# Second linear attention: GpSimd holds a group's last three decay products back until DVE has scaled the next keys

## The chip, the cores and the metric

The kernel runs on one core of one Trainium2 chip. The metric is the device time of one execution in microseconds (us); lower is better. The engines are PE (TensorE, matrix products), DVE (VectorE), ACT (ScalarE), POOL (GpSimd) and SP (SyncE, which issues most transfers). Each runs its own stream of instructions in order and waits for the others by semaphores.

## What is computed

The program is a small language-model tower of four layers over 32 sequences of 128 tokens, width 256. The change lies in the attention part of the third layer (called L2), a linear attention of 16 heads of width 16:

```
q, k, v = proj(Wq), proj(Wk), proj(Wv)
k = k / max(norm(k), 1e-12);  k_bar = k.mean(-1)
gamma = sigmoid(W_gamma * k_bar + b_gamma)
lam   = sigmoid(W_lambda * k_bar + b_lambda)
rho   = (1 - lam) * gamma
S_t = rho_t * S_(t-1) + (1 - rho_t) * outer(v_t, k_t)
y_t = q_t . S_t
out = y @ Wo.T
```

The kernel does not step through time. For each sequence and head it forms the 128x128 table of products of decays (DVE, a scan along a row), multiplies it by the products of queries and values, and multiplies the result by the keys, which were scaled by (1 - rho) / norm.

## The kernel before

The 32 sequences are taken in eight groups, n = 0 to 7, of four sequences ("tiles" b = 0 to 3). The orders of all engines are written out by hand in functions called `linear`; groups 0 to 5 run in a loop that holds two groups, 6 and 7 are written out behind it. While group n is worked on, its keys having been made earlier, the gates and scaled keys of group n + 1 are made, and the raw keys of group n + 2.

For one tile b the steps are: PE fills four banks `x{b}_r` with decays (L2297) and four banks `a{b}_r` with the products of queries and values (L2284). DVE scans the four x banks into `DD` (L1694, input in PSUM and a constant in SBUF) and makes the product for r = 0 itself (L1698). ACT copies the other three a banks into `PM` (L1082), and POOL multiplies them in place: three "decay products" `PM * DD`, both in SBUF, at L770 in `decayed(st, g, b)`. Each counts up the semaphore `products2`. PE then makes the tile's output `y{b}` (L2313) in `outputs2`, which waits for `products2`.

`PM` and `DD` hold two tiles, one in each half, so a tile's products must be done before DVE scans the tile after the next.

PE's order for a group is: decays and queries 1, projection of the group before, y0, decays and queries 2, y1, decays and queries 3, q and v of group n + 1 (L284, 16 matmuls with 512 columns), the rows of decays of group n + 1 (`rt`, L2323), y2, decays and queries 0 of group n + 1, transposes and keys of group n + 2 (L264, L284), y3.

DVE's order is: decays 1, residual (L278), decays 2, layer-norm statistics of group n + 2 (L239 to L245), decays 3, then for group n + 1 `key_gates` (L1658 sums keys; L1660, L1666 to L1669 are small operations on 128x64 with SBUF inputs), `ln_apply` of group n + 2 (L250), `key_rows` (L1673 to L1678, whose last one lets PE do L2323), `scaled_keys` (L1681 and two L1686, whose last counts up `keys_ready`), decays 0, and the norms of the keys of group n + 2 (L1653, L1654). ACT makes the sigmoid of the gates (L1070) between L1669 and L1673, after it has copied q (L1065).

POOL's order, L771 on, is: two key norms by a power (L761) of group n + 1, `decayed` 1, the other two key norms, `decayed` 2, the reciprocal root for the layer norm (L256), `decayed` 3, `decayed` 0. `decayed` 3 are the three products that the change holds back.

What stands in the program behind `decayed` 3 are only `decayed` 0 and, in the next turn, the key norms.

Of the kernel before, what the change touches and what calls it, by code (L numbers as in the profile page):

```python
# [125 lines left out]
def build(nc, T, out, last_stage=99):  # L126
    ctx = ExitStack()
    with ctx:
# [8 lines left out]
        def signal(name, per):  # L137
            s = Signal(sem(name), per)
            signals.append(s)
            return s  # L140
# [89 lines left out]
        def stored(eng, st, name, g):  # L230

            eng.wait_ge(bank_free[st.bank(name)], st.nth(name, g))
# [21 lines left out]
        def ln_rstd(pool, n):  # L254
            pool.wait_ge(moments_ready, n + 1)
            pool.tensor_tensor(rstd, varb, minus_half, ALU.pow).then_inc(rstd_ready, 1)  # L256
# [151 lines left out]
        def up_pair(n):  # L408
# [54 lines left out]
        gates_in, gates_out, parts_ready, keys_ready = (signal("gates_in", 1), signal("gates_out", 1),  # L463
                                                        signal("parts_ready", 1), signal("keys_ready", 1))
# [213 lines left out]
        def _(pool):  # L678
# [78 lines left out]
            def key_norms(n, part):  # L757
                if part == 0:
                    pool.wait_ge(norm2_ready.sem, norm2_ready.at(n, 1))
                q = slice(part * HEADS, part * HEADS + HEADS)  # L760
                ins = pool.tensor_tensor(RNORM[:, q], SSQ[:, q], HALF64[:, q], ALU.pow)  # L761
                if part == GT - 1:
                    ins.then_inc(rnorm_ready.sem, 1)

            def decayed(st, g, b):
                for r in range(1, 4):
                    stored(pool, st, f"x{b}_{r}", g)
                    stored(pool, st, f"a{b}_{r}", g)
                    at = 4 * (b % 2) + r
                    pool.tensor_tensor(PM[:, at, :], PM[:, at, :], DD[:, at, :], ALU.mult).then_inc(products2.sem, 1)  # L770

            def linear(st, g, n, more, more2):
                if more:
                    key_norms(n + 1, 0)
                    key_norms(n + 1, 1)
                decayed(st, g, 1)
                if more:
                    key_norms(n + 1, 2)
                    key_norms(n + 1, 3)
                decayed(st, g, 2)  # L780
                if more2:
                    ln_rstd(pool, n + (N_L2 + 2))
                decayed(st, g, 3)
                if more:
                    decayed(st, g, 0)
# [4 lines left out]
            with pool.Fori(0, NG // 2 - 1) as i:  # L790
                for s in range(2):
                    linear(l2, i * 2 + s, i * 2 + s, True, True)
            linear(l2y, 0, NG - 2, True, False)
            linear(l2z, 0, NG - 1, False, False)
            end_stage(pool, 6)

# [51 lines left out]
            for i in range(TILES3):  # L848
# [4 lines left out]
                for u in range(TU):  # L853
                    n = i * TU + u
# [1772 lines left out]
```

## Time and profile before

| quantity | value |
|---|---|
| median of 3 runs | 2609.24 us (2608.02 to 2613.73) |
| the profiled execution, its time | 2617.71 us |
| the profiled execution, its span | 2615.9 us |
| mean granted TensorE clock, of full speed | 0.921 |
| the second linear attention in it, from about 1283 us to 1613 us | 330 us |
| that stretch: PE, DVE, POOL, ACT busy | 263.40, 261.33, 217.37, 118.03 us |

The span is what the profiler saw between the first and the last instruction; 1.8 us of the execution's time lie outside it. The profiled execution was 8.5 us longer than the median of the unprofiled runs. A granted clock of 1.00 is 2.4 GHz and 0.50 is 1.2 GHz; a value between is a mixture over the stretch.

### The profile page before, as it was taken

The page shows a single profiled execution, that of the slowest core. Times are in us where ns is not written, and L with a number is a line of the kernel's source. Part 1 is how long each engine was busy: PE and PEld are TensorE (multiplying, and loading weights), DVE is VectorE, ACT ScalarE, POOL GpSimd, SP SyncE. Part 2 cuts the span into 40 slices and gives each one's busy share as a digit, 9 for nine tenths or more (in the row PEclk, how much of TensorE's full clock was granted, in tenths as well). Part 3 has the DMA queues.
Part 4 walks back from the last instruction along what each step waited for, and adds up shares of the span by engine and source line. Part 5 has one row for each costly group of instructions (what it writes and reads, how often), then busy time and mean ns, then how long its engine had stood idle before and what let it go on. Part 6 is the DMA issues. An engine that isn't in the chain of part 4 may idle for free. (4 is left out here: it accounts for less than half of the span.)

```text
span 2615.9 us, 36004 instructions
## 1 busy us (share of the span) xinstructions
PE 2154.6 (82%) x12208; PEld 1430.6 (55%) x12209; DVE 1744.0 (67%) x3419; ACT 797.0 (30%) x1303; POOL 557.0 (21%) x492
## 2 busy tenths in 40 slices
PE   2899996699999798609688786888887999975998
PEld 1566665556666543308555554555554555564665
DVE  1788875756665346897587877899985555664332
ACT  1455552111111238883133432121211222211121
POOL 6442200100010000000375663000001000034443
PEclk9899998999999899959888887999998999966999
DMA  2110002110111002360000001000003000040110
GB/s 53 27 26 17 14 1 73 36 33 16 33 25 24 0 0 89 129 218 1 1 1 0 0 0 37 1 0 0 0 0 128 16 8 16 16 124 21 48 51 14
DMA packets 64894, 84.96 MB, mean 32 GB/s; under 512 B 12328, under 2 KB 48968, under 8 KB 64820
## 3 DMA queue, kind: packets, MB, share of 16 engines
q1 hardware_dynamic: 55300, 67.94, 8.1%
q0 software_dynamic: 9520, 16.09, 2.4%
q8 instruction: 40, 0.66, 0.1%
q14 instruction: 34, 0.28, 0.0%
HBM read 55.12 MB, written 23.75 MB: 30 GB/s over the span
## 5 line engine op out<-in xcount | busy, mean ns | idle before, releaser
L284 PE MATMUL ps<-work,weights_b 128*128 128x512 f32 x896 | 420.1, 624 | 30.2 <-ACT work L270 18.3
L256 POOL TENSOR_TENSOR small<-small 128x4 f32<-128x4 f32 x67 | 68.2, 1018 | 1216.1 <-DVE small L245 1216.1
L284 PE MATMUL ps<-weights_b,work 128*128 128x256 f32 x1272 | 302.1, 391 | 23.7 <-ACT work L1186 6.4
L284 PEld LDWEIGHTS ps<-work,weights_b 128*128 128x128 f32 x896 | 177.0, 201 | 247.8 <-issue 223.8
L284 PE MATMUL ps<-work 128*128 128x352 f32 (+2 forms) x944 | 275.6, 444 | 42.8 <-ACT work L1156 25.6
L284 PEld LDWEIGHTS ps<-weights_b,work 128*128 128x128 f32 x1272 | 244.2, 195 | 73.6 <-issue 20.9
L284 PEld LDWEIGHTS ps<-work 128*128 128x128 f32 (+1 forms) x944 | 177.0, 196 | 131.2 <-issue 41.9
L284 PE MATMUL ps<-work,weights_a 128*128 128x512 f32 x384 | 172.3, 606 | 21.7 <-ACT work L270 21.0
L284 PE MATMUL ps<-weights_a,work 128*128 128x256 f32 (+1 forms) x384 | 90.9, 395 | 81.6 <-DVE work L1642 73.4
L1694 DVE TENSOR_TENSOR_SCAN work<-ps,work 128x512 f32<-128x512 f32 x128 | 148.8, 1206 | 6.8 <-PE ps L2297 4.7
L770 POOL TENSOR_TENSOR work<-work 128x512 f32<-128x512 f32 x96 | 119.5, 1271 | 69.9 <-ACT work L1082 56.0
L284 PEld LDWEIGHTS ps<-work,weights_a 128*128 128x128 f32 x384 | 73.0, 194 | 111.7 <-issue 86.5
L264 PE MATMUL ps<-consts,work 128*128 128x128 f32 x512 | 75.8, 296 | 70.4 <-DVE work L250 41.7
L694 POOL DMA_INDIRECT weights_b<-emb,small x128 | 122.5, 957 | 41.7 <-issue 37.7
L284 PEld LDWEIGHTS ps<-weights_a,work 128*128 128x128 f32 x384 | 77.5, 222 | 93.9 <-DVE work L1642 74.2
L250 DVE TENSOR_SCALAR work<-residual,small 128x256 f32 (+1 forms) x252 | 93.5, 434 | 37.0 <-POOL small L256 37.0
L264 PEld LDWEIGHTS ps<-consts,work 128*128 128x128 f32 x512 | 61.8, 151 | 102.1 <-issue 76.9
L278 DVE TENSOR_TENSOR residual<-ps,residual 128x512 f32 (+1 forms) x86 | 58.0, 686 | 70.2 <-PE ps L284 37.3
L1303 DVE TENSOR_REDUCE small<-ps 128x4 f32<-128x512 f32 x128 | 87.1, 680 | 23.2 <-PE ps L2058 22.5
L239 DVE BATCH_NORM_STATS2 small<-residual 128x6 f32 (+1 forms) x268 | 93.6, 411 | 10.1 <-ACT residual L875 7.7
L270 ACT ACTIVATE work<-ps 128x512 f32<-128x512 f32 x106 | 58.0, 601 | 137.5 <-PE ps L264 137.4
L761 POOL TENSOR_TENSOR work<-work 128x16 f32<-128x16 f32 x32 | 92.2, 2900 | 34.1 <-DVE work L1654 34.0
(357 smaller groups left out, 3798.2 us busy)
## 6 DMA issues: line engine op xcount, KB each, us to landing
work<-w SPq DMA_DIRECT2D x28, 512.0 KB, 8.5
raw_up<-work SPq DMA_DIRECT2D x24, 512.0 KB, 2.6
work<-raw_up SPq DMA_DIRECT2D x24, 512.0 KB, 3.5
work<-work SPq DMA_DIRECT2D x64, 130.0 KB, 3.0
final_rows<-residual SPq DMA_DIRECT2D x8, 512.0 KB, 2.9
weights_b<-emb,small POOLq DMA_INDIRECT x128
weights_b<-l_in SPq DMA_DIRECT2D x1, 1024.0 KB, 7.2
weights_b<-l_out SPq DMA_DIRECT2D x2, 512.0 KB, 6.5
```

What stands on the lines that cost most here:

```text
L239: v.bn_stats(stats[:, j, :], H[:, group * GT + j, :]).then_inc(ln_chain, 1)
L250: ins = v.tensor_scalar(XN[:, j, :] if dst is None else dst[:, j, :], H[:, group * GT + j, :], moments[:, j, 0:1], rstd[:, j:j + 1], ALU.s ...
L256: pool.tensor_tensor(rstd, varb, minus_half, ALU.pow).then_inc(rstd_ready, 1)
L264: mm = pe.transpose(ps[:, j * P:(j + 1) * P], XN[:, j, k * P:(k + 1) * P], IDENT)
L270: act.activation(XT[:, k, :], filled(act, st, f"xt{k}", g), ACT.Copy) \
L278: v.tensor_tensor(h, ps.rearrange("p (a b) -> p a b", a=2), h, ALU.add) \
L284: mm = pe.matmul(out_ap, w, x, start=(i == 0), stop=(i == len(pairs) - 1))
L694: pool.indirect_dma_start(E4[:, g % 2, 4 * j + h, :], None, T["emb"], bass.IndirectOffsetOnAxis(HASHES[:, h, g * GT + j:g * GT + j + 1], 0)) \
L761: ins = pool.tensor_tensor(RNORM[:, q], SSQ[:, q], HALF64[:, q], ALU.pow)
L770: pool.tensor_tensor(PM[:, at, :], PM[:, at, :], DD[:, at, :], ALU.mult).then_inc(products2.sem, 1)
L1303: v.reduce_max(MX[:, 4 * r:4 * r + 4], ps, AX.X).then_inc(max_ready.sem, 1)
L1694: v.tensor_tensor_scan(DD[:, 4 * (b % 2) + i, :], filled(v, st, f"x{b}_{i}", g), STARTS, 0.0, ALU.mult, ALU.add).then_inc(free(st, f"x{b}_ ...
```

## The change

In every group that has a next one (0 to 6), GpSimd waits, ahead of `decayed` 3, for the semaphore that DVE counts up with the last instruction of `scaled_keys` of group n + 1. No arithmetic is changed and no instruction changes its place on its engine.

```
@@ -780,6 +780,8 @@
                 decayed(st, g, 2)
                 if more2:
                     ln_rstd(pool, n + (N_L2 + 2))
+                if more:
+                    pool.wait_ge(keys_ready.sem, keys_ready.at(n + 1, 1))
                 decayed(st, g, 3)
                 if more:
                     decayed(st, g, 0)
```

`keys_ready.at(n + 1, 1)` is the count that says that the keys of group n + 1 are scaled; PE waits for the same semaphore before it makes y0 of that group.

On POOL, in the loop's first group, the layer norm's root (L256) is followed by register work and the first held product (L770). Before, ahead of it stands a wait for the bank of its query products and for its scan only:

```order
L256 TENSOR_TENSOR small<-small 128x4 [waits moments_ready]
L232 REGISTER_ALU
L232 REGISTER_ALU [waits bank_free1]
L770 TENSOR_TENSOR work<-work 128x512 [waits bank_free5]
L232 REGISTER_ALU
```

Now the same place reads as follows:

```order
L256 TENSOR_TENSOR small<-small 128x4 [waits moments_ready]
L232 REGISTER_ALU [waits keys_ready]
L232 REGISTER_ALU [waits bank_free1]
L770 TENSOR_TENSOR work<-work 128x512 [waits bank_free5]
L232 REGISTER_ALU
```

Nothing moved; one wait was added, and the three held products and the three behind them now stand behind it.

## Rows read from the trace of the kernel before

**Rows 1.** The page, part 1: busy time (share of the span) x instructions.

```profile
PE 2154.6 (82%) x12208; PEld 1430.6 (55%) x12209; DVE 1744.0 (67%) x3419; ACT 797.0 (30%) x1303; POOL 557.0 (21%) x492
```

**Rows 2.** Windows, three turns between L2323 rows: busy PE, PEld, DVE, ACT, POOL; clock, DMA.

```profile
1374.20:1413.70 39.50, 30.58 (x316) 20.29 (x316) 33.19 (x54) 15.34 (x30) 27.27 (x17) 0.96 0.00 1
1413.70:1457.60 43.90, 35.85 (x316) 23.93 (x316) 34.46 (x54) 15.55 (x30) 27.26 (x17) 0.81 0.00 0
...
1536.60:1578.10 41.50, 35.80 (x316) 24.00 (x317) 31.63 (x39) 15.66 (x30) 26.28 (x16) 0.79 0.00 1
```

**Rows 3.** Waits from 1334 to 1578 us: total, times, longest.

```profile
PE ps L2323 <- DVE work L1678: 12.5, 6, 3.3
...
PE ps L2313 <- POOL work L770: 10.5, 6, 1.9
```

**Rows 4.** Timeline of PE: start, duration, instruction [idle before <- releaser].

```profile
1374.28 0.40 PE L2323 MATMUL ps<-identb,work 128*48 128x128 bf16 x4 [1.34 <-DVE work L1678]
...
1384.15 1.08 PE L2313 MATMUL ps<-work 128*32 128x128 f32 x32
...
1397.03 1.08 PE L2313 MATMUL ps<-work 128*32 128x128 f32 x32 [1.46 <-POOL work L770]
...
1401.65 8.83 PE L284 MATMUL ps<-work,weights_b 128*128 128x512 f32 x16 [0.70 <-ACT work L1082]
1413.78 0.40 PE L2323 MATMUL ps<-identb,work 128*48 128x128 bf16 x4 [3.30 <-DVE work L1678]
...
1427.56 1.08 PE L2313 MATMUL ps<-work 128*32 128x128 f32 x32
...
1578.11 0.38 PE L2323 MATMUL ps<-identb,work 128*48 128x128 bf16 x4 [0.65 <-DVE work L1678]
```

**Rows 5.** Timeline of DVE, key gates of the third turn.

```profile
1407.89 0.69 DVE L1660 SCALAR_TENSOR_TENSOR work<-work 128x64 f32<-128x64 f32 x1 [0.23 <-DVE work L1658]
1408.62 1.19 DVE L1666 TENSOR_TENSOR work<-work 128x64 f32<-128x64 f32 x1
1409.73 1.30 DVE L1667 SCALAR_TENSOR_TENSOR work<-work 128x64 f32<-128x64 f32 x1
1411.06 0.23 DVE L1668 TENSOR_TENSOR work<-work 128x64 f32<-128x64 f32 x1
1411.20 0.22 DVE L1669 TENSOR_TENSOR work<-work 128x64 f32<-128x64 f32 x1
```

**Rows 6.** Timeline of POOL, the same stretch.

```profile
1402.58 3.72 POOL L770 TENSOR_TENSOR work<-work 128x512 f32<-128x512 f32 x3
1406.26 1.01 POOL L256 TENSOR_TENSOR small<-small 128x4 f32<-128x4 f32 x1
1407.23 3.71 POOL L770 TENSOR_TENSOR work<-work 128x512 f32<-128x512 f32 x3
```

**Rows 7.** Timeline of DVE, key gates ahead of the loop, and of the fourth turn.

```profile
1295.53 0.23 DVE L1660 SCALAR_TENSOR_TENSOR work<-work 128x64 f32<-128x64 f32 x1 [9.03 <-POOL work L761]
...
1296.32 0.22 DVE L1669 TENSOR_TENSOR work<-work 128x64 f32<-128x64 f32 x1
...
1450.64 3.81 DVE L1660 SCALAR_TENSOR_TENSOR work<-work 128x64 f32<-128x64 f32 x1
```

**Rows 8.** Lines L1660, L1694 and L770: duration min/median/max in ns.

```profile
L1660 DVE SCALAR_TENSOR_TENSOR work<-work x8: 226/845/3814, 1295.5 to 1571.7; 128x64 f32<-128x64 f32 x8
...
L1694 DVE TENSOR_TENSOR_SCAN work<-ps,work x128: 1190/1198/1225, 1300.2 to 1601.7; 128x512 f32<-128x512 f32 x128
...
L770 POOL TENSOR_TENSOR work<-work x96: 1256/1270/1291, 1304.2 to 1603.1; 128x512 f32<-128x512 f32 x96
```

**Rows 9.** Timeline of ACT, DVE and POOL: what bounds the shift, and POOL's free time.

```profile
1374.39 1.29 DVE L1686 SCALAR_TENSOR_TENSOR work<-work 128x512 f32<-128x512 f32 x2
1378.55 1.28 POOL L770 TENSOR_TENSOR work<-work 128x512 f32<-128x512 f32 x1 [7.12 <-ACT work L1082]
...
1387.45 5.76 POOL L761 TENSOR_TENSOR work<-work 128x16 f32<-128x16 f32 x2 [4.69 <-DVE work L1654]
...
1407.09 1.27 ACT L1065 ACTIVATE work<-ps,small 128x512 f32<-128x512 f32 x2 [0.45 <-PE ps L284]
```

**Rows 10.** Windows on the clock: the same work behind L2323 in two turns.

```profile
1376.00:1384.00 8.00, 6.40 (x53) 5.02 (x50) 5.16 (x5) 3.29 (x7) 3.77 (x3) 1.00 0.01 3
...
1415.90:1427.50 11.60, 10.13 (x49) 7.57 (x46) 4.93 (x5) 3.37 (x6) 3.75 (x3) 0.58 0.00 0
```

More of the change, by code:

```diff
@@ L782, in linear @@
                     ln_rstd(pool, n + (N_L2 + 2))
+                if more:
+                    pool.wait_ge(keys_ready.sem, keys_ready.at(n + 1, 1))
                 decayed(st, g, 3)
```

## The prediction

> **What bounds the kernel now.** I read the page first. PE is busy 82% of the span and DVE 67% [rows 1], but that is an average over ten stages, and the change touches one. So I cut that stage into turns, each from one L2323 (the rows of decays of the next group) to the next. A turn takes 39.5 us in its usual form and 43.9 us in one case, with neither PE nor DVE busy all of it [rows 2]. A turn is therefore a chain that passes between engines, and the question is which link ends last at which place.
>
> The waits answer it. PE stands still for DVE's L1678 at L2323, 12.5 us in six turns, and for POOL's products ahead of y1, 10.5 us in six [rows 3]. PE's timeline gives the single waits at L2323: 1.34 us in the second turn (n = 1), 3.30 in the third, and, on rows of the same form that are not repeated, 0.65, 2.94, 1.34 and 2.89 for n = 0, 3, 4 and 5, which with the shown ones make the 12.5. The seventh, n = 6, is 0.65 [rows 4]. The sum over seven is 13.1 us. Behind L2323 PE goes on without a long wait, and scans, copies and the next group's norms follow from PE's work. So what is taken off this wait shortens the turn.
>
> Why is DVE late? In the third turn the first small operation starts at 1407.89 and L1669 ends at 1411.42: 3.53 us for five operations [rows 5]. The same five ahead of the loop run from 1295.53 to 1296.54, that is 1.01 us [rows 7]. What differs is POOL. Its three products run from 1407.23 to 1410.94, one every 1.24 us or so [rows 6]. L1666 takes 1.19 us and L1667 1.30 us and ends just after the third product; L1668 and L1669 take 0.23 and 0.22 again [rows 5]. In the fourth turn L1660 alone took 3.81 us, as long as three products [rows 7, 8]. So a small DVE operation that reads two SBUF inputs waits out the product that POOL is in, or several in a row.
>
> [...]
>
> **The change part by part.** It removes nothing and adds one wait per turn, on POOL, in seven turns. The three held products move from beside `key_gates` to behind the last L1686.
>
> *The gain on DVE.* Each turn's key gates should shrink to the 1.01 us. For the third turn that is 3.53 - 1.01 = 2.52 us, less than its wait of 3.30, so 2.52 is the gain there. In the other long turns the same working gives 3.18, 3.60, 2.58, 3.19 and 3.76 us (n = 1, 3, 4, 5, 6), more than PE waits (1.34, 2.94, 1.34, 2.89, 0.65), so there the wait is the gain and the end of PE's own q and v work is late next. In n = 0 the gates took only 1.30 us, since DVE arrived as the products ended; gain 0.29. Sum: 0.29 + 1.34 + 2.52 + 2.94 + 1.34 + 2.89 + 0.65 = 11.97 us, say 12.0.
>
> *Does something else hold L1673?* It needs the sigmoid, which ACT does after the copies of q; in the third turn these end at 1407.09 + 1.27 = 1408.36 [rows 9]. L1669 would end at 1411.42 - 2.52 = 1408.90, so the sigmoid would still wait for DVE, and not for q. PE's matmuls for q and v end at 1401.65 + 8.83 = 1410.48, and L2323 would start at 1413.78 - 2.52 = 1411.26 [rows 4]: about 0.8 us of wait is left there.
>
> *The cost on POOL.* The last L1686 ends 1.46 us after L1678 (1374.39 + 1.29 = 1375.68 in the second turn) [rows 9]. The held products then take 3 x 1.24 = 3.7 us [rows 6]. Without any gain on DVE they would end at 1379.5. Behind them stand `decayed` 0, whose first product started at 1378.55, and it would slip by 1 us or less. Then come the key norms, ahead of which POOL was idle 4.69 us [rows 9]. PE's y3, which needs the held products, starts at 1384.15 [rows 4], 4.6 us after them; DVE waits for them only when it starts decays 1 of the next turn, at about 1387.9. So I cost the late products at nothing. The cover is the key projection on PE; if it were gone, the first 4.6 us of a delay would be free and the rest would count in full. In n = 6 there is no key projection between and y3 follows the queries directly; the held products could come up to 1.4 us late there. DVE's scans of tile 0 cover that, since decays 1 cannot start before these are done. Bound: nothing to 1.4 us once. I take nothing.
>
> *The extra wait itself.* One more semaphore check in POOL's sequencer, on an engine with 4.69 us of slack in the turn. Nothing.
>
> *TensorE's clock.* From L2323 to y3 took 1384.15 - 1374.28 = 9.87 us in the second turn, but 1427.56 - 1413.78 = 13.78 us in the third [rows 4]. The granted clock was 1.00 in the one stretch and 0.58 in the other, close to the lower level of 1.2 GHz [rows 10]. This cost 3.9 us, in n = 2 and again in n = 5, both behind a wait of about 3 us; n = 3 had such a wait and no fall. If shorter waits leave the clock at 2.4 GHz, the two are worth 7.8 us in this profiled execution. A fall can however also come at the wait for y1, which the change leaves as it is: 1.46 us in the third turn without a fall [rows 4], 1.5 to 1.9 us elsewhere [rows 3]. Until now DVE's lateness hid what such a fall cost; it would no longer. So the bounds of this term are -2 (a loss) and +7.8. The profiled execution was 8.5 us above the median, so the typical run probably has fewer of these stretches than this one to win back; I take +2.0.
>
> Sum: 12.0 + 2.0 = 14.0 us. Against the median 2609.24 - 14.0 = 2595.2 us. Against the profiled execution's own time the same terms with both stretches won back make 2617.7 - 12.0 - 7.8 = 2597.9 us.
>
> **The rivals.**
>
> *The clock comes back in full.* Both slow stretches go in the typical run too: 12.0 + 7.8 = 19.8 us, 2589.4 us. For it: both stand right behind the longest waits. Against it: 1.3 us waits and the y1 wait stay or show falls of their own. The Trainium skill (TensorE: Matmul & The Clock Gate, Part 1) says that the throttled state is the default and activity releases it; by that rule, a turn with less waiting would hold the higher clock, and this rival would be the sum. The third and fourth turns only half agree, since waits of equal length ended differently.
>
> *POOL comes late.* If DVE's scans shut the products out, all six would run after the scans. DVE is done with them at about 1381.2 in the second turn; six products take 7.4 us, to 1388.6, so the key norms, which started at 1387.45 [rows 9], come 1.2 us late, and y3 0.8 us. In six turns that is up to 12 us, minus what overlaps: I take 6, so 2609.2 - 12 + 6 = 2603.2 us. Against it: the product takes 1256 to 1291 ns in all 96 cases and the scan 1190 to 1225 ns in 128, though they overlap now [rows 6, 8].
>
> *No change.* DVE's time goes down but PE waits elsewhere for as long, for the chain key norms to y1 above all; or the small operations were slow for another reason. About 2609 us. Against it: that chain starts from the end of PE's key projection and moves with it.
>
> *Slower: the clock falls more often.* The place is behind L2323. There are seven such stretches and two were slow. If all seven were, five more would cost 5 x 3.9 = 19.5 us, against 12.0: 2609.2 + 7.5 = 2616.7 us. It decides from four more on (4 x 3.9 = 15.6 > 12). For it: the clock moves with the position of the work in time, which shifts. Against it: no stretch in the turns shown fell without a wait ahead, and the waits shrink.
>
> **How the numbers follow.** A measurement of this kernel tells 0.2%, 5.2 us, from no change. Chances: forecast 2595.2 us 0.60, with its own range 2590 to 2600; clock in full 0.14; POOL late 0.10; no change 0.10; slower 0.06. Faster by over 0.2% are the first three, less 0.01 for the part of the third that gives back more: 0.83. Within: 0.11. Slower: 0.06. The range reaches from the full clock to the late POOL with a margin, 2586 to 2605 us, which leaves out the last two and a little of the others, just under 2 in 10.
>
> **What the profile of the changed kernel would show.** L1660, L1666 and L1667 at about 0.22 us each, none over 0.8. The three held products after the second L1686, still 1.24 us apart, beside scans of 1.2 us. PE's waits for L1678 down from 12.5 to 1 to 2 us in six turns; the wait for y1 still near 10 us. Usual turns of 36.6 to 38.2 us. No wait of PE for POOL ahead of y3 in groups 0 to 5. The forecast is wrong if the small operations stay above 1 us, if products or scans lengthen when they meet, or if the clock over the turns falls below what it was, 0.79 to 0.96.

## The result, and the profile after

The changed kernel takes 2595.47 us (median of 5 runs, 2594.34 to 2599.92), the kernel before 2609.75 us (median of 5, 2608.02 to 2617.98). The recorded ratio is 0.9929, with a 95% interval of 0.9906 to 0.9952. It is not the quotient of the two medians, which is 0.9945, but that lies inside the interval. The gain is 14.3 us by the medians, 18.5 us by the ratio and 12.5 to 24.5 us by its interval. 2595.2 us was forecast.

The page's first part of the changed kernel, which answers to [rows 1]:

```profile
PE 2142.4 (83%) x12208; PEld 1425.7 (55%) x12209; DVE 1725.8 (66%) x3419; ACT 796.0 (31%) x1303; POOL 556.5 (21%) x492
```

The number of instructions is the same on every engine. DVE is busy 18.2 us less although it does the same work: an operation that waits for GpSimd counts as busy. The key gates of the seven turns took 26.2 us in all before and take 8.2 us now, which is nearly the whole of it. POOL's busy time is unchanged, so it is DVE that had waited.

The line numbers are two higher now behind the added lines. The key gates of the third turn, timeline of DVE (compare [rows 5]), and POOL in the same stretch (compare [rows 6]):

```profile
1402.15 1.19 DVE L1660 TENSOR_REDUCE work<-work 128x64 f32<-128x1024 f32 x1
1403.58 0.22 DVE L1662 SCALAR_TENSOR_TENSOR work<-work 128x64 f32<-128x64 f32 x1 [0.23 <-DVE work L1660]
1403.83 0.22 DVE L1668 TENSOR_TENSOR work<-work 128x64 f32<-128x64 f32 x1
1403.98 0.22 DVE L1669 SCALAR_TENSOR_TENSOR work<-work 128x64 f32<-128x64 f32 x1
...
1404.37 0.22 DVE L1671 TENSOR_TENSOR work<-work 128x64 f32<-128x64 f32 x1
1404.51 1.38 DVE L250 TENSOR_SCALAR work<-residual,small 128x256 f32 x4
...
1407.07 1.29 DVE L1688 SCALAR_TENSOR_TENSOR work<-work 128x512 f32<-128x512 f32 x2
```

```profile
1398.26 3.71 POOL L770 TENSOR_TENSOR work<-work 128x512 f32<-128x512 f32 x3
1401.93 1.00 POOL L256 TENSOR_TENSOR small<-small 128x4 f32<-128x4 f32 x1
1408.60 7.39 POOL L770 TENSOR_TENSOR work<-work 128x512 f32<-128x512 f32 x6 [5.66 <-ACT work L1080]
```

The five operations run from 1403.58 to 1404.59, 1.01 us, where they took 3.53 us. The held products start at 1408.60, after the second L1688 ends at 1408.36, and all six run back to back beside the scans (the view names ACT as the last releaser here, DVE's L1688 in other turns).

The lines that took part, minimum, median and maximum in ns (compare [rows 8]):

```profile
L1662 DVE SCALAR_TENSOR_TENSOR work<-work x8: 224/226/1316, 1291.5 to 1550.9; 128x64 f32<-128x64 f32 x8
...
L1696 DVE TENSOR_TENSOR_SCAN work<-ps,work x128: 1191/1199/1225, 1296.2 to 1578.2; 128x512 f32<-128x512 f32 x128
...
L770 POOL TENSOR_TENSOR work<-work x96: 1256/1265/1280, 1300.2 to 1579.6; 128x512 f32<-128x512 f32 x96
```

Neither the scans nor the products became longer where they meet. The one long first operation, 1316 ns, is in the last turn, n = 6, where it meets the last product of tile 2, which is not held; the key gates take 2.10 us there.

PE's waits from 1295 to 1590 us (compare [rows 3]; that group left out the last turn's 0.65 us):

```profile
PE ps L2315 <- POOL work L770: 12.2, 7, 1.9
...
PE ps L2325 <- DVE work L1680: 2.0, 2, 1.5
```

The wait at the rows of decays went from 13.1 us to 2.0 us. The wait ahead of y1 stayed; a seventh wait for POOL came, which is looked at below. PE's timeline at the same places as [rows 4]:

```profile
1330.47 0.40 PE L2325 MATMUL ps<-identb,work 128*48 128x128 bf16 x4 [1.45 <-DVE work L1680]
...
1336.69 5.40 PE L284 MATMUL ps<-weights_b,work 128*128 128x256 f32 x16 [0.89 <-ACT work L1110]
...
1369.96 0.40 PE L2325 MATMUL ps<-identb,work 128*48 128x128 bf16 x4
...
1407.25 0.41 PE L2325 MATMUL ps<-identb,work 128*48 128x128 bf16 x4
...
1417.12 1.08 PE L2315 MATMUL ps<-work 128*32 128x128 f32 x32
...
1554.65 0.38 PE L2325 MATMUL ps<-identb,work 128*48 128x128 bf16 x4 [0.56 <-DVE work L1680]
...
1559.86 1.08 PE L2315 MATMUL ps<-work 128*32 128x128 f32 x32 [1.75 <-POOL work L770]
```

The turns as windows (columns as in [rows 2]); three of six:

```profile
1369.90:1407.20 37.30, 31.67 (x317) 20.96 (x316) 30.33 (x53) 15.32 (x30) 27.25 (x17) 0.91 0.00 1
1407.20:1445.00 37.80, 32.72 (x317) 22.15 (x316) 31.16 (x53) 15.32 (x30) 27.20 (x17) 0.86 0.00 0
...
1520.10:1554.60 34.50, 28.83 (x317) 19.80 (x316) 28.07 (x38) 15.80 (x31) 26.29 (x16) 1.00 0.00 1
```

Between the first L2323 and the last PE took 1578.11 - 1298.17 = 279.9 us before and 1554.65 - 1294.18 = 260.5 us now, 19.5 us less. 11.1 us of it are the wait. Behind L2323, up to y3, two stretches of 13.78 us had become 9.87 us, and the one behind the rows of n = 0, 9.88 us before, now takes 1342.03 - 1330.47 = 11.56 us, with the key matmuls at 5.40 us for 3.72: a net 6.1 us of clock. The remaining 2.3 us are not traced one by one; over the seven turns PE was busy 221.7 us for 230.7 with the same instructions, at a mean granted clock of 0.87 for 0.85. Behind the last L2325, 1.6 us were lost again (a final projection of 6.71 us for 5.13). Outside the stage the two executions differ by 2.4 us: 4.0 gained ahead of it, where nothing was changed, and 1.6 lost after it. That makes 19.5 - 1.6 + 2.4 = 20.3 us between the spans, more than the 14.3 us of the medians. A second profile of the changed kernel, from the first experiment below, has the same seven turns to within 0.03 us and the same loss behind the last, so the pattern does not belong to one execution.

### The profile page after: what moved, and what is told of

The parts are those of the page before. It is cut to its first block and busy times, and to the rows that moved or that the text cites. A ratio compares the mean times of both kernels' runs of the same rounds, so it can differ in the third digit from the quotient of the medians.

```text
span 2595.6 us, 36004 instructions
## 1 busy us (share of the span) xinstructions
PE 2142.4 (83%) x12208; PEld 1425.7 (55%) x12209; DVE 1725.8 (66%) x3419; ACT 796.0 (31%) x1303; POOL 556.5 (21%) x492
## 5 line engine op out<-in xcount | busy, mean ns | idle before, releaser
L256 POOL TENSOR_TENSOR small<-small 128x4 f32<-128x4 f32 x67 | 68.1, 1017 | 1217.4 <-DVE small L245 1217.4
L770 POOL TENSOR_TENSOR work<-work 128x512 f32<-128x512 f32 x96 | 118.9, 1265 | 56.0 <-DVE work L1688 29.6
```

## The experiments

All kernels below were timed in five rounds, against the kernel before on the same chip. That kernel's median was 2618.7, 2611.4 and 2617.9 us in the three groups, so only ratios are compared between groups. Each ratio is the recorded one, as above, and a gain or loss is clear where its interval leaves out 1. The last columns are PE's waits in the profile, in us, behind the first rows of decays: for DVE at the rows of decays, and for POOL ahead of any output.

| kernel | ratio | 95% interval | wait, rows | wait, POOL |
|---|---|---|---|---|
| before | 1 | | 13.1 | 10.5 |
| the change, again | 0.9930 | 0.9909 to 0.9950 | 2.0 | 12.2 |
| wait already done | 1.0009 | 0.9990 to 1.0028 | 13.1 | 10.5 |
| spare products | 1.0001 | 0.9981 to 1.0021 | 13.1 | 12.2 |
| spare memsets | 0.9967 | 0.9950 to 0.9984 | 8.0 | 12.1 |
| hold to the key gates only | 1.0028 | 1.0008 to 1.0048 | 13.3 | 10.5 |
| hold to the layer norm | 1.0032 | 1.0016 to 1.0049 | 21.6 | 12.2 |
| hold two of three | 0.9943 | 0.9923 to 0.9964 | 2.1 | 10.5 |
| hold past the scans | 0.9994 | 0.9976 to 1.0012 | 1.5 | 26.7 |
| change, products first | 0.9916 | 0.9896 to 0.9936 | 2.2 | 1.2 |
| products first alone | 1.0033 | 1.0015 to 1.0050 | 16.5 | 0 |

**The change again.**

> The changed kernel itself, once more, beside the others of this group, as their reference on the same chip. Every theory expects the ratio measured before, 0.9929 within its interval of 0.9906 to 0.9952. If the clock of TensorE plays a large part, its share may differ from execution to execution and the ratio with it.

0.9930, as the first time; 2595.9 us against 2611.4 us in its group.

**Is it the holding back, or only an instruction more?**

```
-                    pool.wait_ge(keys_ready.sem, keys_ready.at(n + 1, 1))
+                    pool.wait_ge(keys_ready.sem, keys_ready.at(n, 1))
```

> The wait stands at the same place on GpSimd but asks for the keys of the present group, which were scaled a turn ago, so it never holds anything back. Theory (the gain comes from holding the products back): key gates as slow as before the change and the time of the kernel before, ratio 0.998 to 1.002. Rival (the extra instruction shifts GpSimd or the clock's phase enough by itself): a good part of the gain, ratio under 0.996.

The ratio is 1.0009, its interval includes 1, and PE's wait is 13.1 us as before. An instruction more at this place gives nothing that can be measured.

**Does a product at the old place bring the loss back?** The order on GpSimd is the layer norm's root, three spare products, the wait, the held products. One memset ahead of the loop fills the spare buffer, and a wait on its own count stands ahead of the root (both left out here):

```
+                    for j in range(3):
+                        pool.tensor_tensor(SPARE[:, 2 + j, :], SPARE[:, 0, :], SPARE[:, 1, :], ALU.mult).then_inc(spare_ready, 1)
                     pool.wait_ge(keys_ready.sem, keys_ready.at(n + 1, 1))
                 decayed(st, g, 3)
```

> The changed kernel, plus three spare GpSimd products of the same shape (two SBUF inputs, 512 columns, results used by nobody) where the held products used to run; the held ones still wait for the scaled keys. Theory (a DVE operation with two SBUF inputs waits out any GpSimd product): the key gates take 3 to 4.5 us a turn again, PE waits 11 to 14 us in all for DVE at the rows of decays, and the time is within 4 us of the kernel before, about 2609 us. Rival (what counts is where the held products themselves stand): key gates stay at 1.0 us, 2595 to 2597 us.

DVE's key gates there, in the third turn:

```profile
1403.91 0.67 DVE L1669 SCALAR_TENSOR_TENSOR work<-work 128x64 f32<-128x64 f32 x1 [0.23 <-DVE work L1667]
1404.62 1.19 DVE L1675 TENSOR_TENSOR work<-work 128x64 f32<-128x64 f32 x1
1405.73 1.30 DVE L1676 SCALAR_TENSOR_TENSOR work<-work 128x64 f32<-128x64 f32 x1
1407.07 0.22 DVE L1677 TENSOR_TENSOR work<-work 128x64 f32<-128x64 f32 x1
```

The pattern of [rows 5] is back to within 0.02 us, with products on data that nobody reads, and so is the time (1.0001). The key gates take 3.5 to 4.2 us in six of the seven turns, and the seven turns together 281.2 us, for 279.9 before and 260.5 with the change. The data and the semaphores of the held products play no part. What counts is that GpSimd runs such an instruction while DVE runs the key gates.

**Does any GpSimd instruction do it?** The same with three memsets of 1408 columns in place of the spare products:

```
+                        pool.memset(SPARE[:, j, :], 0.0).then_inc(spare_ready, 1)
```

> As the kernel with spare products, but with three GpSimd memsets of about the same duration (1408 columns, some 1.25 us each) in their place, which write SBUF and read nothing. Theory, in the form that it is the reading that collides: key gates of 1.0 us, 2595 to 2598 us. Rival (any GpSimd instruction blocks DVE's two-input operations): key gates of 3 to 4.5 us and about 2609 us.

DVE and, in the second fence, POOL in the third turn:

```profile
1403.81 0.22 DVE L1669 SCALAR_TENSOR_TENSOR work<-work 128x64 f32<-128x64 f32 x1 [0.23 <-DVE work L1667]
1404.06 0.22 DVE L1675 TENSOR_TENSOR work<-work 128x64 f32<-128x64 f32 x1
...
1404.60 0.22 DVE L1678 TENSOR_TENSOR work<-work 128x64 f32<-128x64 f32 x1
1404.74 3.18 DVE L250 TENSOR_SCALAR work<-residual,small 128x256 f32 x4
```

```profile
1403.12 3.69 POOL L790 MEMSET work<- 128x1408 f32 x3
```

Both theories missed the time; the ratio lies between them. The key gates run freely beside the memsets, all at 0.22 us, as the first theory had it. But `ln_apply`, four tensor_scalar operations with one large SBUF input and two numbers per partition each, took 3.18 us instead of 1.38 and did not end before the memsets had; in other turns it was 3.84 us. The wait at the rows of decays grew with it, from 2.0 to 8.0 us. A cast (L1684, one input and no such numbers) that met a memset in the last turn took 0.70 us instead of 0.20. So there are two collisions: operations with two SBUF inputs with instructions that read, and tensor_scalar and cast with instructions that only write.

**What if the products are released earlier?** First after the last operation of the key gates (shown against the changed kernel):

```
-                    pool.wait_ge(keys_ready.sem, keys_ready.at(n + 1, 1))
+                    pool.wait_ge(gates_in.sem, gates_in.at(n + 1, 1))
```

> The held products are released by the last operation of the key gates instead of the scaled keys, so they run beside the rows of decays and the scaling of the keys, which also read two SBUF inputs. Theory: the key gates are free (1.0 us), but the rows of decays and the key scaling wait out the products, so most of the gain is lost: 2603 to 2610 us. Rival (only the key gates matter): 2594 to 2597 us.

Both missed the time. The theory had 2603 to 2610 us against a kernel before of about 2609, a ratio of 0.998 to 1.000; 1.0028 lies above it, and the interval leaves out 1. The whole gain is gone and a little more. Nor is it lost at the place that the theory named. DVE, then POOL, in the third turn:

```profile
1412.18 4.28 DVE L250 TENSOR_SCALAR work<-residual,small 128x256 f32 x4
1416.39 0.21 DVE L1675 TENSOR_TENSOR work<-work 128x64 f32<-128x64 f32 x1
```

```profile
1412.50 3.81 POOL L770 TENSOR_TENSOR work<-work 128x512 f32<-128x512 f32 x3 [1.89 <-DVE work L1671]
```

The layer norm took the whole collision, 4.28 us for 1.38, and the rows of decays came after it; so it was in all six turns that have a layer norm there. So the next run released the products behind the layer norm:

```
-                if more:
-                    pool.wait_ge(keys_ready.sem, keys_ready.at(n + 1, 1))
+                if more2:
+                    pool.wait_ge(xn_ready, n + (N_L2 + 3))
+                elif more:
+                    pool.wait_ge(keys_ready.sem, keys_ready.at(n + 1, 1))
```

> In the turns of the loop the held products are released after the layer norm's last tensor_scalar on DVE (in the last such turn after the scaled keys), so they run beside the rows of decays and the scaling of the keys alone. It separates these from the layer norm, which took the whole collision when the release was after the key gates. Theory (two SBUF inputs wait out a product): the operations of the rows of decays take 1.2 us each while products run, the wait at L1680's reader in PE grows by 2 to 3 us in six turns, ratio 0.998 to 1.002. Rival (these operations slip in between, as they are chained by semaphores and leave gaps): ratio near 0.994.

```profile
1411.78 0.20 DVE L1679 CAST work<-work 128x64 bf16<-128x64 f32 x1
1412.01 1.18 DVE L1680 TENSOR_TENSOR work<-work 128x64 bf16<-128x64 f32 x1
1413.11 1.30 DVE L1681 TENSOR_TENSOR work<-work 128x64 f32<-128x64 f32 x1
1414.44 1.19 DVE L1682 TENSOR_TENSOR work<-work 128x64 bf16<-128x64 f32 x1
1415.55 0.21 DVE L1685 SCALAR_TENSOR_TENSOR work<-work 128x64 f32<-128x64 f32 x1
```

POOL's three products started at 1411.85 there, 0.07 us after the cast (L1679), which escaped. The three tensor_tensor that follow were held, one product each, and the next one came when the products had ended. Where the cast starts behind a product it is held too, in spite of its single input: 1.16 us for 0.20 in three other turns. The rival falls, but the theory was too mild: the wait at the rows of decays grew by 19.6 us in all, 3.3 us a turn for the 2 to 3 expected, and the ratio, 1.0032, lies above its 1.002. The release at `keys_ready` is therefore right not only for the key gates: from the first key gate to PE's rows of decays each of the three groups of operations was held up in one run or another.

**How many have to be held?** Against the kernel before (the third argument says which products are made):

```
-                decayed(st, g, 3)
+                decayed(st, g, 3, (1,))
+                if more:
+                    pool.wait_ge(keys_ready.sem, keys_ready.at(n + 1, 1))
+                decayed(st, g, 3, (2, 3))
```

> Only the second and third product are held back; the first runs at once, beside the first operation of the key gates. Theory (each product blocks DVE for its own duration, and DVE now has a few tenths of slack in most turns): the first operation takes about 0.7 us instead of 0.22, the others 0.22; PE's wait at the rows of decays grows by 0.5 us at most in a turn, and the ratio is within 0.001 of the changed kernel's. Rival (the gain needs GpSimd wholly quiet, the gain is in proportion to the products held): a third of the gain is lost, ratio about 0.995.

In the third turn the first operation took 0.69 us, as expected, but in three others 1.35 us, and the next ones 0.22 us throughout. PE's wait was 2.1 us for 2.0, so the slack took up even the longer ones. The ratio, 0.9943, is 0.0013 above the changed kernel's; the intervals of the two overlap widely. The rival's third of the gain would make 0.995. PE's wait is as the first theory had it; by the time alone the two cannot be told apart.

**What do late products cost?** They wait until DVE has scanned the whole of the next tile 0:

```
-                    pool.wait_ge(keys_ready.sem, keys_ready.at(n + 1, 1))
+                    stored(pool, st, "x0_3", g)
```

> The held products wait further, until DVE has done the last scan of the next group's tile 0, as if the scans shut GpSimd out. It puts a price on late products. Theory (slack of about 4.4 us): six products end about 5 us later than in the changed kernel, the key norms start 1 us late and y1 with them, and y3 waits 0.5 to 1 us: 1 to 2 us a turn, 2601 to 2607 us. Rival (POOL has slack enough): 2594 to 2597 us.

PE, in the third turn:

```profile
1417.99 1.08 PE L2315 MATMUL ps<-work 128*32 128x128 f32 x32 [1.00 <-POOL work L770]
...
1431.14 1.93 PE L2315 MATMUL ps<-work 128*32 128x128 f32 x32 [2.49 <-POOL work L770]
```

y3 waits 1.00 us and y1 2.49 us, as worked out. The six products end 5.5 to 6.2 us later against the rows of decays than in the changed kernel. The six turns from n = 0 on became 237.5 us for 224.2, 2.2 us each, just over the expected 1 to 2. The surprise is the end of the stage, from the last rows of decays on: 1610.67 - 1565.50 = 45.2 us, where the changed kernel took 36.5. There is no key projection there to cover late products, and PE waited up to 7.4 us. Together the whole gain is lost: 0.9994, just above the 0.997 to 0.999 of the theory's 2601 to 2607 us, though the interval reaches into them, and far from the rival's 2594 to 2597 us.

**A version that beats both.** POOL's wait ahead of y1 is now the longest of PE's. The products of tile 1 go ahead of the second key norm:

```
                     key_norms(n + 1, 0)
-                    key_norms(n + 1, 1)
                 decayed(st, g, 1)
+                if more:
+                    key_norms(n + 1, 1)
```

> The changed kernel with GpSimd's decay products of tile 1 moved ahead of the second key norm (a power of 2.9 us), since PE now waits 12 us in all for these products ahead of y1. Theory (after the change PE's own work and this wait are the bound): the wait goes from 12 us to under 3, and DVE's rows of decays are late next, after 0.3 us in some turns and 1.2 us in others: 4 to 7 us faster than the changed kernel, ratio 0.990 to 0.9915. Rival (the key norms come late and hold up the key gates instead): DVE waits at the key gates for the norms and nothing is gained, ratio 0.993 or above.

The median is 2591.91 us (2591.36 to 2593.93) against 2595.9 us for the changed kernel in the same group, ratio 0.9916 against 0.9930. The six times of the one and the six of the other do not overlap, and the median is 4.0 us lower. PE's wait for POOL went from 12.2 us to 1.2. The ratio is 0.0001 above what the theory gave; DVE did not wait for the norms. Most of the 11 us came back as small waits: for ACT's copies ahead of the outputs 7.1 us for 2.8, for DVE's scans ahead of the decays 10.1 us for 4.0. In the profiles the stage is shorter by 2.0 us only, 0.6 in the seven turns and 1.4 behind them; the rest of the difference lies outside it. So the wait was removed as forecast, but how much of the 4.0 us comes from it is open.

The same reordering on the kernel before:

> The kernel before, without the hold, but with the products of tile 1 ahead of the second key norm, as in the run in which this was added to the changed kernel. Theory (before the change DVE's key gates bound the turns, and PE's wait for y1 ran beside them): PE's wait for y1 goes, its wait at the rows of decays grows by as much, and the ratio is 0.998 to 1.001. Rival (the two waits add up independently): 4 us faster, ratio about 0.9985 or below, down to 0.996.

It is slower, 1.0033. The rival is refuted, and the theory is right on where the wait went, but it missed the time. The wait ahead of y1 is gone, the one at the rows of decays rose only from 13.1 to 16.5 us, and DVE's key gates were still blocked (4.1 to 4.8 us in six turns). As above, the waits for ACT and for DVE's scans grew, by 4.3 and 6.0 us. Three turns are 44.7 to 45.7 us long. Over the seven turns PE was busy 242.5 us for 230.7 with the same matmuls, at a granted clock of 0.81 for 0.85: the clock is most of the 14.5 us that these turns became longer. Why it fell more often is open; no run holds it constant.

## Why the prediction was right

*The place and the cause.* DVE's small operations wait out GpSimd's products: shown by the spare products, which bring back both the pattern and the time, and by the already satisfied wait, which brings nothing. The key gates went to 1.01 us, as taken from the undisturbed rows [rows 7], in six turns of seven; in the seventh they took 2.10 us, against the sign "none over 0.8", since a product that is not held was still running.

*The size.* The term of 12.0 us measured 11.1 in the profile: the mechanism was right. Its parts were not all hit. In n = 0 a wait of 1.45 us is left where I had left 0.36, because PE's q and v matmuls took 8.70 us there instead of 10.20. In n = 2 I had left 0.8 us of wait and none is left, because PE itself was slower (busy 31.7 us in that turn for 30.6, clock 0.91 for 0.96). In n = 6 I had left none and 0.56 us is left. So I was 1.1 and 0.6 us too high and 0.8 us too low.

*The clock.* The term of 2.0 us, within -2 and +7.8, was the weakest of the sum. The gain by the medians, 14.3 us, less the profile's 11.1 leaves 3.2 us for everything else; the ratio's 18.5 us would leave 7.4. In the profiled pair it was 6.1 us behind L2323. Both slow stretches went, and one of 1.7 us came elsewhere. That a median execution has fewer of them than the profiled one before is made likely, not shown, by the kernel with the satisfied wait: its profile, 2606.2 us in span, needs 277.4 us between the first and last rows of decays, against 279.9 us. The size +2.0 was a choice between bounds, and that the sum came within 0.3 us of the median is in part luck: a wait term 0.9 us too high and a rest 1.2 us too low make the difference. The rival "slower" counted seven stretches at 3.9 us; only six have the key projection behind the rows of decays.

*POOL's cover.* That late products cost nothing in the turns held, with no wait for POOL ahead of y3 in groups 0 to 5. In n = 6 a wait of 1.75 us came, of the kind that I had bounded by 1.4, and DVE's scans did cover it: from the last rows of decays to the last y2, 22.55 us before and 22.55 us now. Behind that, 1.6 us were lost in both profiles of the changed kernel, in the final projection at the lower clock; I had this end at nothing. What I said of a longer delay, that 4.6 us of it are free and the rest counts in full, was too kind: 5.5 to 6.2 us cost the whole gain, 2.2 us a turn and 8.7 us at the end. I had the end of the stage down as covered for its 1.4 us, and did not ask what covers it beyond that.

*What I did not see.* I explained the collision by two SBUF inputs alone, and for the layer norm between `key_gates` and `key_rows` I asked nothing, since no product had ever reached it. Had the held products been released at the end of the key gates, it would have cost the whole gain. The change was right at this place for a reason that I had not given. The trace of the kernel before already held a sign: in the layer-norm statistics a tensor_scalar with one input, elsewhere 0.17 us long, started behind a product and ended with it:

```profile
1323.38 1.07 DVE L245 TENSOR_SCALAR small<-small 128x4 f32<-128x4 f32 x1
```

```profile
1323.17 3.71 POOL L770 TENSOR_TENSOR work<-work 128x512 f32<-128x512 f32 x3
```

The first of these three products ended at about 1324.43, L245 at 1324.45.

*The skill's rules.* The Trainium skill (SBUF — State Buffer, "Who interferes with whom") states for tensor_scalar that it can enter a mode that takes the shared ports, and that a two-input DVE operation contends with reads of GpSimd but not with writes. The memset run agrees with both halves: 0.22 us for the one, 3.18 instead of 1.38 us for the other. That such a mode was in use no run shows; alone, the four operations take 1.38 us, with no other speed of them to compare.

## What to carry to other kernels

When the same small operation has two durations in a trace, such as 0.22 and 1.2 us, put the other engine's timeline beside it; if it ends where an instruction of the other engine ends, it was kept waiting while it counted as busy, and no view of waits shows it. Holding back work that nobody needs soon is then a gain, if the release stands behind every operation that can collide and ahead of the point where the held work is needed. Measure this slack at the end of the loop too, where the cover is missing, and remove the nearer bound first: the same reordering went with 4 us less behind the change and with 0.3% more without it.

## What the runs showed of the hardware

- A tensor_scalar on 128x256 float32 with one large SBUF input was held up by memsets of GpSimd (3.18 to 3.84 us for four, instead of 1.38) and by its products (4.28 us), while tensor_tensor on 128x64 ran at 0.22 us beside the memsets. A cast on 128x64 was held up as well: 0.70 us beside a memset and 1.16 us beside products, instead of 0.20.
- DVE doesn't always get its turn between two products. L1660 took 3.81 us once before the change, through all three [rows 7], although the products follow each other at 1.24 us and it started at the same time as the first, 1450.64; elsewhere one operation got through after each product, at 1.2 to 1.3 us.
- Scans with one input in PSUM and one in SBUF never lengthened beside six products in a row: at most 1225 ns in 128, before and after.
- TensorE ran at its lower clock in stretches that came and went when only waits of a few us had changed. Behind the rows of decays a stretch of 9.87 us became 13.78 us in two of six turns before the change and 11.56 us in one of six after it.
